# Layer-norm arithmetic moved from VectorE to GpSimd, and attention work put ahead of the splitting of weight groups

### What does this kernel compute?

```python
h = tok(x)                                   # patches @ W_proj, class token, positions
h = h + L0_attn(layernorm(h))                # 12 heads, latent scores, softmax
h = h + L0_ffn(layernorm(h))                 # 8 experts, top 2, gelu; its own layer norm at the end
h = h + L1_attn(layernorm(h))                # token statistics attention: w * Pi / (1 + dots)
h = h + L1_ffn(layernorm(h))                 # 8 experts, top 2, silu(g) * u; plus a shared expert

def layernorm(x):                            # eps = 1e-5
    return (x - mean(x)) / sqrt(var(x) + eps)
```

### What was edited?

Three things. The addition of eps and the offset of every norm run on GpSimd, beside the power, with the offset in two steps (product, then times -1); so does the addition of eps of the first mixture's own norm. On GpSimd and ScalarE the attention work of a tile stands ahead of the splitting of a weight group. On TensorE the down product of a window's first tile stands at the end of tile 3 instead of behind that tile's hidden product.

```diff
     def norm_moments(dve, n):
         for p in range(NP):
             ...
             dve.bn_aggr(mv[:, p, :], stats[:, p, :]).then_inc(PREP["mv"].sem, 1)
-        dve.wait_ge(PREP["mv"].sem, PREP["mv"].at(n, NP))
-        dve.tensor_scalar(rstd[:], mv[:, :, 1], EPS, None, ALU.add).then_inc(PREP["ve"].sem, 1)
-
-    def norm_offset(dve, n):
-
-        dve.wait_ge(PREP["rs"].sem, PREP["rs"].at(n, 1))
-        dve.scalar_tensor_tensor(nbias[:], mv[:, :, 0], -1.0, rstd[:], ALU.mult, ALU.mult).then_inc(PREP["nb"].sem, 1)
 
     def norm_pool(pool, n):
+        pool.wait_ge(PREP["mv"].sem, PREP["mv"].at(n, NP))
+        if n:
+            pool.wait_ge(PREP["xn"].sem, PREP["xn"].at(n - 1, NP))
+        pool.tensor_scalar(rstd[:], mv[:, :, 1], 1.0, EPS, ALU.mult, ALU.add).then_inc(PREP["ve"].sem, 1)
         pool.wait_ge(PREP["ve"].sem, PREP["ve"].at(n, 1))
         pool.tensor_tensor(rstd[:], rstd[:], mhalf[:], ALU.pow).then_inc(PREP["rs"].sem, 1)
+        pool.wait_ge(PREP["rs"].sem, PREP["rs"].at(n, 1))
+        pool.tensor_tensor(nbias[:], mv[:, :, 0], rstd[:], ALU.mult).then_inc(PREP["nm"].sem, 1)
+        pool.wait_ge(PREP["nm"].sem, PREP["nm"].at(n, 1))
+        pool.tensor_scalar(nbias[:], nbias[:], -1.0, 0.0, ALU.mult, ALU.add).then_inc(PREP["nb"].sem, 1)
...
             def out_rstd(c):
+                pool.wait_ge(fmv.sem, fmv.at(c, NP))
+                if c:
+                    pool.wait_ge(fh.sem, fh.at(c - 1, NP))
+                pool.tensor_scalar(yrstd[:], ymv[:, :, 1], 1.0, EPS, ALU.mult, ALU.add).then_inc(fve.sem, 1)
                 pool.wait_ge(fve.sem, fve.at(c, 1))
                 pool.tensor_tensor(yrstd[:], yrstd[:], mhalf[:], ALU.pow).then_inc(frs.sem, 1)
...
# GpSimd, window(w)
+                    if w >= 2:
+                        attention(t, m, A)
                     if (w, t) in SPLIT:
                         group_low_first(SPLIT[w, t])
                     if (w, t - 1) in SPLIT:
                         group_low_second(SPLIT[w, t - 1])
-                    if w >= 2:
-                        attention(t, m, A)
...
# ScalarE, window(w)
+                    if w >= 2:
+                        attention(t, m, A)
                     if (w, t) in SPLIT:
                         group_high(SPLIT[w, t])
-                    if w >= 2:
-                        attention(t, m, A)
...
# VectorE: all calls of norm_offset go, and in out_moments:
-                dve.wait_ge(fmv.sem, fmv.at(c, NP))
-                dve.tensor_scalar(yrstd[:], ymv[:, :, 1], EPS, None, ALU.add).then_inc(fve.sem, 1)
...
# TensorE, window(w)
-                    if s >= LAG:
-                        down(*((w, t - LAG) if t >= LAG else (w - 1, tiles_of(w - 1) + t - LAG)))
+                    if s >= LAG and t != LAG:
+                        down(*((w, t - LAG) if t > LAG else (w - 1, tiles_of(w - 1) + t - LAG)))
                     if t == A["post"] and w:
                         mixture_turned(w - 1)
...
                     if w >= 2:
                         attention(t, m, A)
+                    if t == LAG:
+                        down(w, 0)
```

More of the change, by code:

```diff
@@ L232, in plain @@
         eng.sem_inc(wait_taken, 1)
-    PREP = dict(st=sig("norm_stats", NP), mv=sig("norm_meanvar", NP), ve=sig("norm_vareps"), rs=sig("norm_rstd"), nb=sig("norm_offset"),
+    PREP = dict(st=sig("norm_stats", NP), mv=sig("norm_meanvar", NP), ve=sig("norm_vareps"), rs=sig("norm_rstd"), nm=sig("norm_mean_scaled"), nb=sig("norm_offset"),
                 xn=sig("norm_normed", NP), tw=sig("norm_normed_twice"), t0=sig("norm_turned"),
@@ L1430, in _ @@
             dve.tensor_tensor(ml[:], flat, mh[:].bitcast(F32), ALU.subtract).then_inc(setup, 1)
-            norm_offset(dve, n_early(0))
             dve.wait_ge(attw_hi, 1)
@@ L1452, in _ @@
             tok_add(2, 0)
-            norm_offset(dve, n_early(1))
             for p in range(NP):
@@ L1472, in _ @@
             latents_dve(dve, 1)
-            norm_offset(dve, n_gates(0))
             for j in range(1, NJ, 2):
@@ L1635, in early @@
                     norm_moments(dve, n_early(n))
-                if t == E["offset"]:
-                    norm_offset(dve, n_early(n))
                 if t == E["turn"]:
@@ L1669, in gates_of @@
                     norm_moments(dve, n)
-                if t == G["offset"]:
-                    norm_offset(dve, n)
                 if t == G["turn"]:
@@ L1727, in attention @@
                         x_stats(dve, n_att(m + 1), (m + 1) * NP)
-                    if t == A["f_offset"]:
-                        norm_offset(dve, n_att(m + 1))
                     if t == A["f_main"]:
@@ L1740, in attention @@
                         x_stats(dve, n_ffn(m), m * NP)
-                    if t == A["d_offset"]:
-                        norm_offset(dve, n_ffn(m))
                 if m + 1 < NC and t in A["sums"]:
```

### What did one profiled run look like?

How to read it: one execution, slowest core, us unless ns; L and a number is a source line. 1 busy time by engine, 2 the same in 40 slices (tenths; PEclk the granted TensorE clock), 3 DMA queues, 4 the chain that set the end, 5 groups by cost and what they waited for, 6 DMA issues and landing times.

```text
span 561.7 us, 10508 instructions
## 1 busy us (share of the span) xinstructions
PE 468.7 (83%) x3776; PEld 446.6 (80%) x3776; DVE 360.9 (64%) x1047; ACT 276.0 (49%) x624; POOL 258.9 (46%) x283
## 2 busy tenths in 40 slices
PE   2758867979797977697998889679999999989993
PEld 2757856969697957596897788669999989989992
DVE  4755557443756665667767688397986679555541
ACT  4134635365556465285366466455445554254331
POOL 0324623143435422645675579765583238424341
PEclk9959968588888999789799889798999999999998
DMA  8700010400020005000204036001300020003000
GB/s 345 324 1 1 1 39 0 141 1 0 1 90 0 2 9 179 0 2 1 88 1 155 4 101 205 1 2 53 100 14 3 3 87 18 13 1 99 18 1 17
DMA packets 21636, 29.75 MB, mean 53 GB/s; under 512 B 7264, under 2 KB 17320, under 8 KB 21072
## 3 DMA queue, kind: packets, MB, share of 16 engines
q1 hardware_dynamic: 21584, 29.07, 15.6%
HBM read 28.07 MB, written 0.99 MB: 52 GB/s over the span
## 4 chain that ended last, share of the span: by engine, by line
PE 51%; DVE 22%; ACT 11%; issue 9%; POOL 4%; DMA 1%; DVEq 0%; POOLq 0%; ACTq 0%
PE banks L222 19%; ACT xn L286 4%; PE banks L656 3%; DVE z_raw L1705 2%; PE banks L632 2%; PE banks L1922 2%; PE banks L1918 2%; PE banks L1923 2%; PE banks L1920 2%; PE banks L1919 2%; PE banks L1822 2%; DVE nbias L277 2%; DVE score_max_recip L542 2%; PE banks L2058 1%; PE banks L2059 1%
## 5 line engine op out<-in xcount | busy, mean ns | idle before, releaser
L1081 POOL TENSOR_TENSOR z<-z_raw,zh 128x296 fp32r<-128x296 f32 x136 | 111.9, 823 | 211.5 <-ACT zh L1275 211.4
L1275 ACT ACTIVATE zh<-z_raw 128x296 fp32r<-128x296 f32 x136 | 60.7, 446 | 77.9 <-DVE z_raw L1705 77.8
L1692 DVE TENSOR_TENSOR z_raw<-gates,banks 128x296 f32<-128x296 f32 (+1 forms) x88 | 40.2, 457 | 36.7 <-PE banks L222 27.1
L1270 ACT ACTIVATE banks<-banks 128x296 f32<-128x296 f32 x72 | 29.0, 403 | 51.8 <-PE banks L222 51.6
L222 PE MATMUL banks<-xh,big 128*128 128x296 f32 x128 | 35.6, 363 | 20.0 <-DVE z_raw L1705 19.9
L222 PE MATMUL banks<-xh,gate_up_high 128*128 128x296 f32 x144 | 46.9, 326 | 2.2 <-DVE z_raw L1705 2.2
L222 PE MATMUL banks<-xl,gate_up_high 128*128 128x296 f32 x144 | 43.8, 304 | 0.0
L1267 ACT ACTIVATE banks<-banks,pack 128x296 f32<-128x296 f32 x64 | 30.6, 478 | 26.5 <-PE banks L222 26.3
L222 PE MATMUL banks<-xr,gate_up_low 128*128 128x296 f32 x144 | 43.6, 303 | 0.0
L222 PE MATMUL banks<-xr,gate_up_high 128*128 128x296 f32 x144 | 43.5, 302 | 0.0
L222 PE MATMUL banks<-xh,gate_up_low 128*128 128x296 f32 x144 | 43.4, 301 | 0.0
(11 more groups left out here) (267 smaller groups left out, 1573.6 us busy)
## 6 DMA issues: line engine op xcount, KB each, us to landing
gates<-gate_rows_of_chunks SPq DMA_DIRECT2D x68, 148.0 KB, 3.7
gate_up_low_raw<-in_w_ffn SPq DMA_DIRECT2D x9, 512.0 KB, 4.6
big_raw<-in_w_ffn SPq DMA_DIRECT2D x3, 1024.0 KB, 14.7
big_raw<-in_patches SPq DMA_DIRECT2D x3, 888.0 KB, 10.9
down_low_raw<-in_w_ffn SPq DMA_DIRECT2D x9, 128.0 KB, 4.4
mid_raw<-in_w_att SPq DMA_DIRECT2D x1, 1152.0 KB, 7.3
mid_raw<-in_patches SPq DMA_DIRECT2D x1, 888.0 KB, 4.7
out<-h SPq DMA_DIRECT2D x4, 222.0 KB
```

Source lines behind the costliest of these rows:

```text
L1081: pool.tensor_tensor(zl[:, s % RING1], zg[:, s % RING1], zh[:, s % RING1].bitcast(F32), ALU.subtract).then_inc(low_done, 1)
L1270: act.activation(gate_bank(s), gate_bank(s), ACT.Silu).then_inc(activated, 1)
L1275: act.activation(zh[:, s % RING1], zg[:, s % RING1], ACT.Copy).then_inc(high_done, 1)
L1692: dve.tensor_tensor(z[q:q + n], gates[e][q:q + n], banks[q:q + n, UP, 0:NT], ALU.mult).then_inc(times_up_done, 2 * n // 128)
```

### How fast was the old version?

| | |
|---|---|
| time, median of 3 runs | 562.87 us (559.75 to 562.98) |
| profiled execution, its own time | 563.45 us |
| its span | 561.7 us |
| TensorE busy | 468.7 us (83%) |
| VectorE busy | 360.9 us (64%) |
| ScalarE busy | 276.0 us (49%) |
| GpSimd busy | 258.9 us (46%) |
| mean granted TensorE clock | 0.911 |
| chain that ended last, by engine | TensorE 51%, VectorE 22%, ScalarE 11%, issue 9%, GpSimd 4% |

### Did it help?

Change in run time: -2.6%.

The changed kernel takes 547.55 us, median of 4 runs (546.29 to 548.93), against 562.92 us for the kernel before (559.75 to 563.16) beside it. The ratio is 0.9741, with a 95% interval of 0.9703 to 0.9778. That is 15.4 us less where 6.4 were forecast; the time lies under the range.

The account below looks back on a forecast made before the run. TensorE was fullest at 83% busy, but waited for short chains through other engines where the change acts. 9 + 3 - 4 = 8 us less, about 2 taken back by other waits: 556.5 us, range 549 to 563.

Parts of the forecast that it names:

- The hold, put at some 9 us: Norm offset on VectorE, held up by GpSimd: five places on the chain, 0.7 to 4 us each, go away.
- GpSimd's longer arithmetic, put at 4 us back: Three small operations on GpSimd at each of 16 norms: 0.4 us more per norm, on the chain in about ten.
- The new order, put at 3 us: Window with six of nine weight groups: power no longer waits for low parts (1.30 + 0.74 us); one other place pays.
- The move on TensorE, put at nothing: Tile 3: changes nothing, as TensorE's program has no other work between the old and the new place.
- Other waits, put at 2 us taken back: Waits that end just behind the removed ones take back about 2 us of the gain.
- The other side, 569 us: Hold mostly hidden behind ScalarE and GpSimd work; slower GpSimd arithmetic delays low parts TensorE awaits: 569 us; chance of slower 0.08.

### Why the prediction had the direction right and the size wrong

**The main cause.** VectorE made the offset of each norm, -mean x rstd on 74x4 elements, behind GpSimd's power, while GpSimd went on to its next long subtraction or addition. In ten of the 16 places VectorE's operation was then held until GpSimd had done one to three of these: the 16 offsets took 17.0 us where 2.4 suffice. The change makes the offset on GpSimd itself, so this hold is gone. With the kernel before and one added wait, by which GpSimd lets VectorE finish the offset first, every offset took 0.14 to 0.16 us and the kernel 0.9711 (0.9664 to 0.9757) of the time before (548.4 us, median of six), as fast as the whole change (0.9741, 0.9703 to 0.9778). Neither the offset's place in VectorE's program nor VectorE's wait for the power had changed there, and the rest of VectorE's work had not become shorter (343.9 us before, 345.6 with the wait). And a product of the same form that nobody reads, added to the changed kernel so that the 16 of them lasted 17.6 us, took the ratio back up to 0.9909; one that slipped in unheld cost nothing (0.9707).

**What VectorE and GpSimd share.** The Trainium skill says in "SBUF — State Buffer", section "Who interferes with whom", that VectorE's second pair of SBUF ports is GpSimd's, that an instruction of VectorE with two SBUF inputs and a GpSimd instruction that reads SBUF exclude each other, and that the one that issues first goes first. The traces agree: the offset (mean and rstd, both in SBUF) begins 0.13 us behind GpSimd's 128x768 subtraction and takes 4.24 us, while the gating product with one input in PSUM takes 0.46 us beside a subtraction of the same size in the changed kernel. That hold lasts over three GpSimd instructions in a row (232.18 to 236.54 us). The ports themselves show in no run here.

**The hold, put at some 9 us: the step that failed.** The mechanism was read rightly (a 74x4 operation that lasts until GpSimd's third operation is done), and its size was wrong. The sum took five places on the chain of waits, of 0.7 to 4 us. The chain is a poor place to count: it has the offset's name for over 0.6 us in six places, 8.1 us together, and in the largest hold, 4.24 us long, it had 0.32 us under that name and 3.85 us as "issue", time with no cause shown. The excess over all 16 offsets in the trace was 14.6 us. And a hold works twice: it delays ScalarE's normed values, and it stops what stands behind it in VectorE's order. When the changed kernel got a held product on VectorE that nobody reads, 1.7% came back, of which some can be VectorE's longer wait ahead of it; with ScalarE waiting for that product too another 1.5%. Taken away by the one added wait, the hold was worth 2.9%, some 16 us, a little more than its own length; how much of this is a higher granted clock on TensorE (up to 4.1 us in the window where the changed kernel's trace gains most) is open. The sum also left out that the additions of eps were held on VectorE, for another 3.6 us.

**GpSimd's longer arithmetic, put at 4 us back.** The small operations took 0.19 to 0.20 us each, at the low end of the estimate (0.2 to 0.25). The price can only be taken from a difference: the norm arithmetic moved alone gave 0.979, the hold taken away without moving it 0.9711, so some 0.8%, 4.4 us. The two intervals overlap (0.9739 to 0.9841 and 0.9664 to 0.9757), the second kernel pays with an idle GpSimd, and the first also frees the held additions of eps; the size is not shown. If it holds, moving the arithmetic was a dearer way to remove the hold than a wait.

**The new order, put at 3 us.** With the attention work ahead of the weight groups as the only change the kernel took 0.9965 (0.9932 to 0.9997) of the time before, 2 us less. Right within the noise.

**The move on TensorE, put at nothing.** Right by the programs: TensorE's sequence of instructions is the same in both kernels, since tile 3 has no other work on TensorE between the two places. No run tested it alone.

**Other waits, put at 2 us taken back.** Nothing of it shows: the hold's 16.3 us, less 4.4, plus 2.0 for the order is 13.9 us, and 15.4 were measured.

**The other side, 569 us,** rested on VectorE's hold being hidden behind other work in most places. It is not hidden, since taking it away gave 2.9%. Only with the hold, ScalarE behind it, and GpSimd's longer arithmetic together was a kernel slower than before: 566.1 us, 0.6%.

**The chances** (0.50 for faster by over 1%) and the range (549 to 563) leaned on the 9 us; summing the offset's durations over the whole span and not along the chain would have given both a lower start.

### What carries over to other kernels?

Compare an instruction's longest duration with its shortest of the same shape; where a tiny VectorE operation lasts microseconds beside GpSimd work, sum the excess over all its instances, and look for "issue" pieces in the chain right behind it. Where two engines hand a small result to each other, let the one that would go on with long work wait for the other's small answer, or keep the small steps on one engine: at the largest place here a wait of 0.3 us replaced a hold of 4.1. And before an added operation is taken as proof of anything, look in its trace whether it met the condition that it was meant to meet.

### What did the runs show of the hardware that was not expected?

- A gap on GpSimd decides. With a product of the same form behind the same wait for the power, 15 of 16 were not held; in 11 of these places GpSimd's next instruction stood behind a semaphore of its own and began 0.04 to 0.05 us later than VectorE's.
- A hold seems to work the other way too. In the changed kernel GpSimd's product of the offset usually takes 0.20 us; where VectorE was converting a table it took 0.91 and ended 0.05 us behind VectorE's conversion. No run tested this (timeline of GpSimd, then of VectorE):

```profile
229.34 0.91 POOL L280 TENSOR_TENSOR nbias<-mv,rstd 74x4 f32<-74x4 f32 x1
```

```profile
229.72 0.49 DVE L1765 CAST heads<-const 128x768 fp32r<-128x768 f32 x1
```

- Other VectorE operations are still held in the changed kernel: two of the last additions of the first mixture's own norm, 0.41 us each elsewhere, take 3.58 us in one place. What VectorE kept takes 5.4 us more than before, so some holds only moved on to the next operation.

```profile
248.34 3.58 DVE L1613 SCALAR_TENSOR_TENSOR h<-y,out_rstd_buf,h 74x192 f32<-74x192 f32 x2
```

No run tried to free these.
